# Loads of B moved behind the first Toeplitz loads, warm-up matmuls in three places, and low-rank products inside the third column group

### What is the reference?

```python
def reference(x, lengths, log_dt, C, log_A_real, A_imag, D, W, b, A, B, gate_w, gate_b):
    mask = (arange(1024) < lengths[:, None])
    u = x * mask[:, None, :]                            # x: (32, 64, 1024)
    dt = exp(log_dt); a = -exp(log_A_real) + 1j * A_imag; dtA = a * dt[:, None]
    Cs = (C[..., 0] + 1j * C[..., 1]) * (exp(dtA) - 1) / a
    k = 2 * einsum('hn,hnl->hl', Cs, exp(dtA[:, :, None] * arange(1024))).real
    y = (causal_convolution(u, k) + u * D[:, None]) * mask[:, None, :]
    out = y @ W.T + b
    selected = argmax(y @ gate_w.T + gate_b)            # of ranks 8, 16, 32, 64
    out += (y @ A[:r].T) @ B[:, :r].T                   # r = RANKS[selected], row by row
    return x + out
```

### What was edited?

In SyncE's list the loads of the gate's bias, of B and of the bias rows move from before the first kernels' store to behind the second Toeplitz load. The warm-up matmuls, whose result is not used, are 4, 4 and 5 in three places instead of 4 and 6 in two. In every tile but the first, the products with B of groups 2 and 0 come after block 5 of group 1 (before, this was so in the last tile alone), and VectorE splits the turned low-rank values before it takes the kernels of the tile after the next.

```diff
-WARM_UP = (4, 6)
+WARM_UP = (4, 4, 5)
...
             load_x(1, 1)
             sp.dma_start(len_i[:], lengths.partition_broadcast(P)).then_inc(len_in, 16)
+            sp.wait_ge(pad_out, 16)
+            store_kernels(0)
+            load_toep(0, 0)
+            store_kernels(1)
+            load_toep(1, 1)
             sp.dma_start(gate_bias[:], gate_b.partition_broadcast(P)).then_inc(gate_in, 16)
             sp.dma_start(b_raw[:], lora_b).then_inc(b_in, 16)
             sp.wait_ge(bias_zeroed, 1)
             sp.dma_start(bias_raw[0:HALF], lora_b[0:HALF]).then_inc(bias_in, 16)
             for row in (HALF, LAST):
                 sp.dma_start(bias_raw[row:row + 1], bias.partition_broadcast(1)).then_inc(bias_in, 16)
-            sp.wait_ge(pad_out, 16)
-            store_kernels(0)
-            load_toep(0, 0)
-            store_kernels(1)
-            load_toep(1, 1)
...
                         multiply(t, u, c, k)
-                        if isinstance(t, int) and (t, c, k) == (TILES - 1, 1, LAST_K):
+                        if (c, k) == (1, LAST_K):
                             multiply_z(t, (2, 0))
...
-                multiply_z(t, (1,) if isinstance(t, int) and t == TILES - 1 else (2, 0, 1))
+                multiply_z(t, (1,))
...
             sum_waves(0, 0)
             sum_reach(0)
+            warm_up(WARM_UP[0])
             swap_waves(1, 1)
             sum_waves(1, 1)
-            warm_up(WARM_UP[0])
+            warm_up(WARM_UP[1])
             sum_reach(1)
             sum_squares(1, 1)
-            warm_up(WARM_UP[1])
+            warm_up(WARM_UP[2])
...
                     split_x(t + 1, 1 - u)
+                split_z(t - 1)
                 if known(t + 2, TILES):
                     take_kernels(t + 2)
-                split_z(t - 1)
                 finish(t - 1, 1 - u)
```

### What does the profiler show before the change?

One profiled execution on the slowest core, in us unless ns is written; L12 is line 12 of the kernel. 1 busy time (PEld: TensorE's weight loads), 2 busy tenths in 40 slices (PEclk: granted clock), 3 DMA queues, 4 the chain that ended last, 5 costly groups with the idle time before them and its releaser, 6 DMA issues.

```text
span 339.4 us, 8175 instructions
## 1 busy us (share of the span) xinstructions
PE 310.1 (91%) x2908; PEld 233.9 (69%) x2908; DVE 215.2 (63%) x763; ACT 158.8 (47%) x321; POOL 3.7 (1%) x20
## 2 busy tenths in 40 slices
PE   0147998979999999999999999999999999999996
PEld 0024975846868696868777786869686877868664
DVE  7985679886666758576666666674867465433232
ACT  3996498468254444628272644445372422201000
POOL 4000000000000000000000000000000000000000
PEclk9999999997999999999999999999999999999999
DMA  7937956156845757382918375574829192813011
GB/s 261 412 110 242 323 171 253 41 179 230 281 164 184 260 171 273 112 317 85 324 71 277 143 237 204 183 258 143 299 86 350 67 297 94 308 67 124 2 62 62
DMA packets 33201, 65.58 MB, mean 193 GB/s; under 512 B 7386, under 2 KB 9562, under 8 KB 33180
## 3 DMA queue, kind: packets, MB, share of 16 engines
q1 hardware_dynamic: 33180, 65.30, 55.7%
HBM read 55.81 MB, written 8.68 MB: 190 GB/s over the span
## 4 chain that ended last, share of the span: by engine, by line
PE 79%; DVE 13%; DMA 4%; issue 2%; ACT 2%; DVEq 0%; SPq 0%
PE lin L576 48%; PE conv L553 26%; PE lin L597 4%; DVE w_lo L683 2%; DMA toep<-kernels 2%; DMA kernels<-k_parts 1%; ACT w_hi L432 1%; DVE y_lo L1004 1%; PE k_sums L526 1%; DVE y L683 1%; DMA rate<-rates 1%; DVE res L683 1%; PE z_turned L586 1%; DVE ex_p L683 1%; DVE sm_n L683 0%
## 5 line engine op out<-in xcount | busy, mean ns | idle before, releaser
L576 PE MATMUL lin<-w_hi,y_hi 128*128 128x364 f16 x384 | 122.6, 319 | 0.1
L576 PE MATMUL lin<-w_hi,y_lo 128*128 128x364 f16 x384 | 122.4, 319 | 0.0
L576 PE MATMUL lin<-w_lo,y_hi 128*128 128x364 f16 x384 | 122.2, 318 | 0.0
L553 PE MATMUL conv<-x_hi,toep 128*128 128x256 f16 (+7 forms) x1024 | 103.9, 229 | 3.2 <-DMA toep<-kernels 2.2
L553 PE MATMUL conv<-x_lo,toep 128*128 128x256 f16 (+7 forms) x512 | 96.4, 228 | 0.0
L553 PEld LDWEIGHTS conv<-x_hi,toep 128*128 128x128 f16 x1024 | 80.3, 99 | 8.5 <-DVE x_lo L867 4.4
L576 PEld LDWEIGHTS lin<-w_hi,y_lo 128*128 128x128 f16 x384 | 37.4, 97 | 22.4 <-issue 0.3
L683 DVE SCALAR_TENSOR_TENSOR y<-conv,y_scale,mask 128x256 f32<-128x256 f32 x64 | 28.0, 479 | 38.9 <-PE conv L553 38.8
L438 ACT ACTIVATE y_hi<-y 128x1024 f16<-128x1024 f32 x16 | 16.9, 1056 | 76.3 <-DVE y L683 76.3
L576 PEld LDWEIGHTS lin<-w_hi,y_hi 128*128 128x128 f16 x384 | 37.5, 98 | 20.8 <-issue 0.5
L576 PEld LDWEIGHTS lin<-w_lo,y_hi 128*128 128x128 f16 x384 | 37.6, 98 | 20.4 <-issue 0.3
(11 more groups left out here) (158 smaller groups left out, 270.8 us busy)
## 6 DMA issues: line engine op xcount, KB each, us to landing
toep<-kernels SPq DMA_DIRECT2D x32, 1024.0 KB, 8.0
xc<-x_cols SPq DMA_DIRECT2D x16, 512.0 KB, 3.8
res<-x_rows SPq DMA_DIRECT2D x16, 512.0 KB, 9.5
out<-res SPq DMA_DIRECT2D x15, 512.0 KB, 2.8
w_raw<-weights SPq DMA_DIRECT2D x4, 1092.0 KB, 8.4
kernels<-k_parts SPq DMA_DIRECT2D x64, 4.0 KB, 1.4
swapped<-wave SPq DMA_DIRECT2D x24, 32.0 KB, 2.4
b_raw<-lora_b SPq DMA_DIRECT2D x1, 512.0 KB, 15.1
```

What stands on the lines that cost most here:

```text
L553: mm = pe.matmul(conv[h // 2][:, h % 2, d:BLOCKS], toep[:, u, h, part, d * P:(d + 1) * P], x[:, u, h, 0:n], start=(d == 0 and part == 0 an ...
L576: mm = pe.matmul(lin[c][:, 0:CH], first[:, u, k], second[:, k, c * CH:(c + 1) * CH], start=(k == 0 and first is y_hi and second is w_hi), ...
```

### How long did it take before?

| | |
|---|---|
| median of 3 runs | 340.23 us (339.78 to 340.41) |
| the profiled execution | 341.2 us, span 339.4 us |
| TensorE matmul busy | 310.1 us (91%) |
| VectorE busy | 215.2 us (63%) |
| ScalarE busy | 158.8 us (47%) |
| HBM traffic | 190 GB/s over the span |
| chain that ended last | PE 79%, DVE 13%, DMA 4%, issue 2%, ACT 2% |
| TensorE's longest waits | 6.7 us and 6.9 us (both before 14 us), 2.2 us for `toep`, 2.0 us for `z_open` |

### What was expected?

TensorE sets the end without gaps from about 77 us; before that, transfer order and the first convolution's pace bound the chain. With 2.4 us won by the weights' scale, 340.2 - 2.4 = 337.8 us, range 335.3 to 340.3.

### Did it help?

Change in run time: +1.3%.

The changed kernel takes 344.2 us (median of 4 runs, 342.86 to 345.0), the kernel before 340.0 us (median of 4). The ratio is 1.0131, with a 95% interval of 1.008 to 1.0183: slower by 1.3%. The profiled execution of the changed kernel took 342.86 us with a span of 341.1 us; that of before had a span of 339.4 us.

A forecast was written before the change was run, and what follows sets the result against it.

The forecast's parts named there:

- The earlier first convolution: First Toeplitz load starts about 3 us earlier, ends near 27 us; convolution follows warm-up without gap, 1 to 3 us more.
- The landing of gate_bias: Behind both Toeplitz loads: second store issued at 24.86 us, second megabyte out near 28 us, gate_bias landing near 35 us.
- The queue behind the wait: After VectorE's wait for gate_bias, the matmul on the sum runs near 35.5 us; 2 to 2.5 us reach the weights' scale.
- The price named for a slower end: TensorE, waiting for gate_bias, falls to half pace and runs the second convolution in it: 3 us or more, 341.5 us.
- The products of B: In the steady tiles, z_parts needed about 0.9 us sooner: no stall, perhaps 0.02 us a tile for an operand type change.

The follow-up runs named there:

- the changed start alone: The changed kernel with the products of B and the split of the low-rank values put back as before in every tile: 343.67 us, ratio 1.0121.
- the products of B alone: The kernel before with only the products of B and the earlier split of the low-rank values as in the change: 339.91 us, ratio 1.001.

### Why was the prediction wrong?

**The main cause.** gate_bias, 2 KB, was issued at 30.54 us behind both Toeplitz loads and landed at 39.88 us. VectorE, which works its list in order, waited 9.27 us for it ahead of the sum of the weights' squares. All scaling of the weights hangs on that sum, and the scale came 3.26 us later than before the change. With gate_bias alone put back to its early place, the changed kernel took 334.98 us instead of 344.2. With gate_bias alone made late in the old kernel, that took 345.27 us instead of 339.98.

**The earlier first convolution: right in time and size, its reason not shown.** Forecast was a start near 27 us and 1 to 3 us back from the pace of its first matmuls. It started at 27.24 us, and the first 48 matmuls took 3.16 us instead of 5.92. With gate_bias early, 5.0 us of this reach the end (334.98 against 339.98; in the traces the last part of the second tile's linear layer starts at 71.91 instead of 76.90 us). How much is owed to the late B and how much to the warm-up was not tried apart. The old kernel with only gate_bias late gives a hint: there the old warm-up was followed, after 1.27 us without work, by a first convolution at full pace (3.05 us for 48 matmuls). The forecast put the half pace down to the 2.2 us in which TensorE stood idle; in that trace the six warm-up matmuls just ahead of the wait were already at half pace (512 columns each, about 0.43 us apart), so the wait is not shown to be its cause.

**The landing of gate_bias: the step that failed.** It was put near 35 us, and landed at 39.88 us. Two terms were mis-sized, both for small transfers that queue behind large ones. The second store of kernels was to be done near 28 us and took 4.38 us of the chain to 29.5 us: it stood behind the first Toeplitz load, whose second transfer was issued at 21.4 us and landed after 7.8 us, at 29.2. And the second Toeplitz load, taken as one megabyte, was given the 7 us from 28 to 35. It is two transfers of 1,024 KB each, 2 MB in all, and the median from issue to landing is already 8.0 us for one of them on the page of before:

```profile
toep<-kernels SPq DMA_DIRECT2D x32, 1024.0 KB, 8.0
```

The two land differently. In the changed kernel, SyncE's queue around them and the landing of the second alone:

```profile
29.55 0.95 SPq L276 DMA_DIRECT2D toep<-kernels  x2
30.54 0.50 SPq L325 DMA_DIRECT2D gate_bias<-gate_b  x1
```

```profile
DMA to landing us min/median/max: 9.5/9.5/9.5
```

Issued at 29.5 and 30.0 us they took 6.1 and 9.5 us. So the second landed at 39.5 us, and gate_bias, issued right behind it, landed 0.4 us after that. The trace of before already had this pair, with 6.2 and 9.4 us.

The Trainium skill, in "DMA: Bandwidth & Descriptors", section "Queues, rings and completion order", says that each DMA engine takes the descriptors of a ring in order, and that a transfer's semaphore increment lands only after the earlier writes of that engine. By that rule the 2 KB cannot be reported before the writes of the 2 MB that stand ahead of them on the same DMA engines; the trace agrees, with 39.5 and 39.88 us.

**The queue behind the wait: missed.** The forecast had the matmul on the sum 2.3 us earlier than before, went straight from it to the scale, and so won 2 to 2.5 us there. While VectorE waited, its other work had piled up: the waves' products and two operations on y, 39.97 to 41.28 us, ran ahead of the scale. The matmul on the sum ended near 40.3 us and VectorE used its result at 41.28 us; before it was 37.8 and 38.0 us. That is nearly 1 us more. So instead of about 2.4 us earlier, the scale came 3.26 us later (41.98 against 38.72 us): 4.6 us of that miss by the matmul on the sum (40.11 against a forecast 35.5) and 1 us by the queue.

**The price named for a slower end: the pace, not the cause.** The forecast's way to 341.5 us was a TensorE that falls back to half pace while it waits. It did fall back: after 7.74 us of idling, the last 24 matmuls of the first convolution took 2.97 us (40.16 to 43.13), at a granted clock of 0.50 from 40 to 43 us, and before the change 1.61 us (37.83 to 39.44). But this was off the chain, which went on through the scale and ScalarE's split of the weights. The 3.26 us at the scale are the same 3.26 us at 80.16 us, so the half pace added nothing up to there.

**The products of B: right.** No stall and at most 0.02 us a tile was forecast; the steady tile grew by 0.014 us. In the old kernel this part alone gave a ratio of 1.001 (0.9973 to 1.0047).

**From 3.3 us on the chain to 4.2 us in the medians.** The rest was not tied down. A dip of the granted clock near 80 us lengthens the 24 matmuls there from 3.70 to 5.38 us, 1.68 us, when it comes. It came in the profiled executions of the kernel before, of the changed start alone and of the old kernel with gate_bias late, and not in those of the changed kernel, of that kernel with gate_bias early and of the products of B alone. Runs of the kernel before scatter from 337.67 to 341.55 us, with none between 338.77 and 339.98 in the 13 beside the experiments. That the dip makes this difference is likely but not shown, as only one execution of each was profiled; where it comes in some runs and not in others, medians can differ by another amount than the change itself costs.

### What carries over to other kernels?

Before a load is moved, look for who waits for it first and what stands behind that wait in the waiter's own list; here the gate's bias was first used at 59.85 us, but the wait for it stood ahead of an operation needed at 31 us. The tiny transfer issued behind large ones landed 0.4 us after the last of those. So keep such a transfer ahead of them if someone waits for it, and read the landing of each transfer ahead of it, since a median over both hides the slower one. When an engine comes out of a long wait, add to its next result the work that has piled up in front of it.

### What did the runs show of the hardware?

Of the two transfers of 1 MB of the second Toeplitz load, issued 0.45 us apart, the first landed after 6.1 us and the second after 9.5 us in the changed kernel. It was nearly so in the kernel before (6.2 and 9.4) and with gate_bias early (6.1 and 9.7). In the old kernel with gate_bias late the second took 8.2 us (6.0 and 8.2), as for the first Toeplitz load of before (6.1 and 8.2). What followed them in the queue differed: x 0.5 us later in the kernel before, x 2.2 us later where it was 8.2. Whether this makes the difference was not tried.

A window's granted clock of 1.00 can stand for no record at all. In the kernel before, the window with the slow first matmuls (window, length, then busy time with count of TensorE, weight loads, VectorE, ScalarE and GpSimd, the granted clock, DMA share, GB/s):

```profile
30.10:36.20 6.10, 6.09 (x50) 5.39 (x51) 0.62 (x3) 0.85 (x2) 0.00 (x0) 1.00 0.68 188
```

The 128x256 matmuls there follow each other at about 0.21 us, those after 36.2 us at 0.11 us: 256 columns at 1.2 and at 2.4 GHz. The first record of the clock in this trace begins at 36.1 us, so the 1.00 ahead of it is no reading. In the run of the products of B alone, with the same start, the record begins at 26.8 us and shows the half pace:

```profile
30.50:33.60 3.10, 3.10 (x26) 2.68 (x27) 0.57 (x3) 0.53 (x2) 0.00 (x0) 0.50 0.64 227
```

TensorE had been idle for 2.97 us ahead of that stretch. The full pace came back at 33.7 us there, against 36.1 us in the kernel before, and the first 48 matmuls took 4.69 us and not 5.92: about 1.2 us from one execution to the next, in a part that both kernels have alike.

The Trainium skill, in "TensorE: Matmul & The Clock Gate", Part 1, says that the clock gate stands at its lower level by default and that activity releases it. The trace agrees: with 4, 4 and 5 warm-up matmuls and no gap before the convolution, the same matmuls run at 0.11 us from 27.24 us on. TensorE kept the full pace after 1.27 us of idling ahead of 28.63 us (gate_bias late in the old kernel) and after 1.78 us ahead of 35.68 us (gate_bias early). It had lost it after 2.97 us (products of B alone) and after 7.74 us (changed kernel).
